# The low part of the expert activations on VectorE instead of GpSimd

### Which function is being tuned?

```python
h = h + attention(layernorm(h))
# mixture of experts: N = 5280 tokens, E = 8, top 2, hidden 512
buf = zeros((E * cap + 1, D)).at[safe].set(x_rep)      # tokens into the slots of their experts
z = 2.0 * buf
z = z * rsqrt(mean(z * z, -1, keepdims=True) + EPS) * norm_w[:, None, :]
gu = einsum('ecd,ehd->ech', z, w13)
g, u = split(gu, 2, axis=-1)
y = buf + einsum('ech,edh->ecd', silu(g) * u, w2)
out = (cw[:, None] * y_tok).reshape(N, TOP_K, Dx).sum(axis=1)
```

### Which lines change?

VectorE forms act_l, each tile at a place between its other instructions: hidden tile 0 after the second product, tile 1 after the third, tile 2 after the fourth, tile 3 behind `z_scale`. GpSimd keeps the scatter-adds alone, and counts its turns in a new semaphore.

```diff
+        adds_issued = sem("adds_issued")
...
-            def act_lows(e, c, h):
-                pool.wait_ge(act_high, e * CHUNKS * HT + (c * HT + h + 1))
-                nc.gpsimd.tensor_tensor(act_l[:, c % 2, h, :], act[:, c % 2, h, :], act_h[:, c % 2, h, :].bitcast(F32),
-                                        ALU.subtract).then_inc(act_low, 1)
-
...
             def turn3(e, first):
+                if not first:
+                    pool.wait_ge(adds_issued, e)
                 for c in range(CHUNKS):
-                    for h in range(HT):
-                        act_lows(e, c, h)
-                    if c:
-                        add_rows(e, c - 1, first)
-                add_rows(e, CHUNKS - 1, first)
+                    add_rows(e, c, first)
+                pool.engine_nop().then_inc(adds_issued, 1)
...
+            def act_lows(e, c, h):
+                v.wait_ge(act_high, e * CHUNKS * HT + (c * HT + h + 1))
+                nc.vector.tensor_tensor(act_l[:, c % 2, h, :], act[:, c % 2, h, :], act_h[:, c % 2, h, :].bitcast(F32),
+                                        ALU.subtract).then_inc(act_low, 1)
+
...
                 for c in range(CHUNKS):
                     gated(e, c, 0)
                     gated(e, c, 1)
+                    act_lows(e, c, 0)
                     if c + 1 < CHUNKS:
                         zt_l(e, c + 1)
                     elif nxt:
                         zt_l(e + 1, 0)
                     gated(e, c, 2)
+                    act_lows(e, c, 1)
                     gated(e, c, 3)
+                    act_lows(e, c, 2)
                     if c + 2 < CHUNKS:
                         z_scale(e, c + 2)
                     elif nxt:
                         z_scale(e + 1, c + 2 - CHUNKS)
+                    act_lows(e, c, 3)
                     if 0 < c < CHUNKS - 1:
                         y_rows(e, c - 1, first)
```

### What did one profiled run look like?

One profiled execution on the slowest core, in us unless ns is written; L12 is line 12 of the kernel. 1 busy time (PEld: TensorE's weight loads), 2 busy tenths in 40 slices (PEclk: granted clock), 3 DMA queues, 4 the chain that ended last, 5 costly groups with the idle time before them and its releaser, 6 DMA issues.

```text
span 2335.8 us, 58638 instructions
## 1 busy us (share of the span) xinstructions
PE 2082.9 (89%) x18574; PEld 1989.9 (85%) x18574; DVE 1546.4 (66%) x5133; ACT 1189.8 (51%) x3994; POOL 1144.6 (49%) x2150
## 2 busy tenths in 40 slices
PE   3578999999999999999999999999995789999997
PEld 3568999889899998989999899999995788888887
DVE  3445677777767777776777777767774566766663
ACT  3335555555555555555555555555552444444443
POOL 0122445445444544554454455445444376677767
PEclk9769999999999999999999999999997899999999
DMA  9476544454454445444444544444451333333322
GB/s 213 87 215 168 130 109 107 109 124 114 113 126 115 107 109 125 110 112 127 119 107 109 123 113 111 123 123 104 109 125 42 65 69 69 66 63 70 70 44 24
DMA packets 306781, 249.27 MB, mean 107 GB/s; under 512 B 86370, under 2 KB 299457, under 8 KB 306673
## 3 DMA queue, kind: packets, MB, share of 16 engines
q1 hardware_dynamic: 249660, 217.42, 37.2%
q0 software_dynamic: 41984, 19.26, 6.3%
q10 hardware_dynamic: 15093, 12.03, 1.9%
HBM read 121.53 MB, written 108.18 MB: 98 GB/s over the span
## 4 chain that ended last, share of the span: by engine, by line
issue 32%; PE 25%; POOL 18%; DVE 14%; ACT 6%; DMA 3%; POOLq 1%; ACTq 1%; SPq 0%; DVEq 0%
PE bank L1576 22%; POOL slot_rows L773 8%; POOL probs L791 3%; ACT probs L979 2%; DVE neg_max L1317 2%; DVE v_out L1231 1%; DVE zs L1498 1%; DVE o_l L1334 1%; DMA bias_raw<-in_L_attn_b_qkv 1%; DVE o_l L1335 1%; PE bank L1876 1%; POOL rs L717 1%; DVE z_row L1245 1%; PE bank L1741 1%; DVE zs L1497 1%
## 5 line engine op out<-in xcount | busy, mean ns | idle before, releaser
L791 POOL TENSOR_TENSOR probs<-probs,row_inv 83x330 f32<-83x330 f32 x256 | 187.5, 732 | 367.8 <-DVE row_inv L1321 363.2
L979 ACT ACTIVATE probs<-bank,neg_max 83x165 f32<-83x165 f32 x512 | 197.4, 390 | 273.0 <-DVE neg_max L1317 272.8
L1576 PE MATMUL bank<-pt_h,v_h 83*128 83x168 f32 (+1 forms) x1024 | 275.6, 271 | 0.0
L1576 PE MATMUL bank<-pt_l,v_h 83*128 83x168 f32 (+1 forms) x1024 | 265.1, 261 | 0.0
L1576 PE MATMUL bank<-pt_h,v_l 83*128 83x168 f32 (+1 forms) x1024 | 263.8, 261 | 0.0
L773 POOL DMA_INDIRECT slot_rows<-z_row,slot_i x128 | 220.3, 1721 | 40.3 <-issue 37.3
L872 POOL DMA_INDIRECT out_rows<-y_out,token_i x128 | 205.9, 1608 | 47.3 <-issue 39.2
L1576 PE MATMUL bank<-xt_l,wq_hb 128*128 128x166 f32 x768 | 212.6, 277 | 0.0
L1576 PE MATMUL bank<-xt_h,wq_h 128*128 128x166 f32 x768 | 211.0, 275 | 1.6 <-DVE o_l L1335 1.6
L1576 PE MATMUL bank<-xt_l,wq_h 128*128 128x166 f32 x768 | 211.1, 275 | 0.0
L1576 PE MATMUL bank<-xt_h,wq_l 128*128 128x166 f32 x768 | 210.8, 274 | 0.0
(11 more groups left out here) (248 smaller groups left out, 8211.1 us busy)
## 6 DMA issues: line engine op xcount, KB each, us to landing
v_rows<-v_out SPq DMA_DIRECT2D x128, 288.0 KB, 2.6
v_h<-v_rows SPq DMA_DIRECT2D x128, 288.0 KB, 3.9
v_l<-v_rows SPq DMA_DIRECT2D x128, 288.0 KB, 5.4
v_rows<-v_out SPq DMA_DIRECT2D x128, 240.0 KB, 3.0
q_h<-q_h SPq DMA_DIRECT2D x32, 330.0 KB, 3.5
slot_rows<-empty_row ACTq DMA_DIRECT2D x8, 1313.0 KB
zs_in<-slot_rows SPq DMA_DIRECT2D x32, 328.2 KB
up_raw<-in_L_ffn_w SPq DMA_DIRECT2D x8, 768.0 KB
```

What stands on the lines that cost most here:

```text
L791: nc.gpsimd.tensor_tensor(p, p, row_inv[:, g, :].unsqueeze(2).to_broadcast([T0, 2, S]), ALU.mult).then_inc(probs_ready, 1)
L979: last = nc.scalar.activation(probs[:, g % 3, t, 0:S], src[:, t, 0:S], ACT.Exp, bias=neg_max[:, g, t:t + 1], accum_out=row_sum[:, g, t:t + 1])
L1576: last = nc.tensor.matmul(dst, lhs, rhs, start=start and n == 0, stop=stop and n == len(pairs) - 1)
```

### How fast was the old version?

| | us |
|---|---|
| time, median of 3 runs | 2345.26 (2339.01 to 2349.66) |
| the profiled execution, time / span | 2338.04 / 2335.8 |
| TensorE products, busy | 2082.9 (89%) |
| VectorE, busy | 1546.4 (66%) |
| ScalarE, busy | 1189.8 (51%) |
| GpSimd, busy | 1144.6 (49%) |

### Did it help?

New time over old: 0.9748, so faster.

| | before | after |
|---|---|---|
| time, median | 2346.26 us (2339.01 to 2349.66) | 2286.01 us (2285.26 to 2287.70) |
| profiled execution, time / span | 2338.04 / 2335.8 us | 2285.29 / 2283.5 us |
| VectorE, busy | 1546.4 us | 1525.3 us |
| GpSimd, busy | 1144.6 us | 1011.9 us |

The time before is the median of four executions here. The ratio of the times is 0.9748, 95% interval 0.9724 to 0.9772: 60.3 us less by the medians. VectorE took over 128 subtractions and yet is busy for less time.

The account below looks back on a forecast made before the run. TensorE sets the expert stage's pace, its largest wait being for psum banks VectorE empties. Seven transitions at 7.5 us, 52, plus the tail made 57 us; 53 were kept, predicting 2292 us, range 2278 to 2314.

Parts of the forecast that it names:

- The stall: Before chunk 3's down products: z_scale lasts 5.59 us beside GpSimd's subtractions, TensorE waits 4.93 us; the change should remove it.
- The cost on VectorE: Expert stage: 128 added subtractions at 0.585 us, 75 us of work, most of it falling into VectorE's waits.
- The sum per transition: Each of seven expert transitions: 4.4 us wait, 2.6 us slow products, 0.5 us wait for zs; 52 us in all.
- slow products: The 48 down products behind TensorE's wait: 7.56 us against about 4.3 by columns; 2.6 us saved per transition.
- wait for zs: Each expert transition: a smaller wait for zs, 0.5 us to be saved.
- The rest of the wait: TensorE before chunk 3's down products: about 0.5 us remains, as y_rows of chunk 2 awaits chunk 1's scatter-adds landing.
- The tail: Last expert's chain of GpSimd adds: loses the subtractions between them, 3.73 us for three, about 5 with the fourth.
- The way to the slower side: VectorE's 75 us delay products and y_rows that TensorE needs, outweighing the gain: about 2368 us; slower given 0.03.

### Why was the prediction right, and where it was off?

The main cause: before the change VectorE stood still when z_scale, or an instruction with two operands in SBUF, met GpSimd's four subtractions. Once per expert this happened just ahead of y_rows, and TensorE then waited 4.90 to 5.07 us; the change takes the subtractions off GpSimd, and the wait fell to 0.57 to 0.67 us. This is shown from both sides. With GpSimd left to do all its subtractions, but VectorE's instructions at that place changed or moved so that none stood still there, the expert stage fell from 509.2 to 461.4 us, 47.8 of the 54.3 us that the change brought (454.9 us), and the time to 2298.6 us. With 128 subtractions put back on GpSimd for nothing in the changed kernel, the time rose from 2286.0 to 2373.2 us.

- The stall. The prediction took the 5.59 us of one z_scale instruction, beside 4.76 us of GpSimd subtractions, for the cause of TensorE's 4.93 us wait per expert, and held that it would go. After the change no such instruction takes over 0.26 us, and TensorE's wait for y_out, the tile that y_rows writes, fell from 34.6 to 5.0 us in total. Two things in the reading were off. z_scale stood in six of the seven transitions from one expert to the next; in the first it was token_f, the token numbers, that stood 2.18 us, after 3.34 us of waiting for the scatter-adds to land. And z_scale began to stand 0.77 us before the first subtraction's record, which stays unexplained.
- The cost on VectorE. It priced 128 subtractions at 0.585 us each, 75 us, and held that most would fall into VectorE's waits. One takes 0.587 us, and with them cut to 2 columns, 51 us of busy time less, the stage fell by only 2.5 us.
- The sum per transition, predicted as 4.4 us of wait, 2.6 us of slow products and 0.5 us of a wait for zs. Measured over seven transitions: 29.6, 16.3 and 4.1 us, that is 4.2, 2.3 and 0.6 us each. The slow products were a lower clock: in the transition that the prediction reads, the granted clock was 0.50 (1.2 GHz) for 6.2 us behind a pause of 4.9 us, and 1.00 (2.4 GHz) before it; after the change it is 1.00 in these products. The 2.6 us came without a working: in that transition they took 7.56 us, 3.3 us more than the 4.3 us that the prediction worked out for them by columns.
- The rest of the wait. It expected about 0.5 us, bound by the landing of the scatter-adds. The size held, the reason did not: in six of the seven transitions after the change VectorE's own work stands in the chain, the subtraction ahead of z_scale first. The adds' landing stands there in the first transition, and with the subtractions cut to 2 columns in the later one that was looked at. The chain after, in one of the six:

```profile
2150.56 0.58 DVE act_l L1519
2151.14 0.23 DVE zs L1492
```

- The tail was mis-sized. It expected 5 us less in the last expert, since four subtractions stood between two groups of adds on GpSimd. From the first add of chunk 1 to the first of chunk 2 it was 2317.89 - 2305.95 = 11.94 us before and 2265.67 - 2253.74 = 11.93 us after: GpSimd now spends the time waiting for y_out, which comes behind TensorE's products (the wait shows ahead of tick, a one-element instruction).

```profile
2260.51 0.63 POOL L676 TENSOR_TENSOR tick<-tick 1x1 f32<-1x1 f32 x1
2265.30 0.18 POOL L676 TENSOR_TENSOR tick<-tick 1x1 f32<-1x1 f32 x1 [4.16 <-DVE y_out L1530]
```

The chain before named the subtractions there because they ended last, not because nothing else would have taken their place. That the total came out all the same was partly luck: 57 us were summed and 53 kept; the stage fell by 54.3 us, 50.0 of them in the three terms above and 4.3 us that I don't assign, and the medians lie 60.3 us apart, with executions of the kernel before between 2338 and 2353 us.

- The way to the slower side, VectorE's extra work holding up the products, did not occur: in the changed kernel no wait of TensorE for act appears, while with the needless subtractions put back on GpSimd there is one, 10.9 us. Here VectorE's extra work cost little as long as it did not stand still.

The Trainium skill, page "SBUF — State Buffer", section "Who interferes with whom", says that GpSimd and VectorE share a pair of SBUF ports. It says that a tensor_scalar can run in a mode that takes this pair, but not in the form that also writes out its accumulator. It says that a VectorE instruction with two SBUF inputs contends with a GpSimd instruction that reads SBUF. The runs agree with the last two: plain z_scale, a tensor_scalar, stood for up to 5.59 us, token_f for up to 2.31 and act_l for up to 5.29 us, both with two SBUF inputs, while z_scale in the summing form kept 0.41 us beside the subtractions. That ports are what is shared, no run here shows by itself.

### What carries over to other kernels?

Where one short instruction has now and then twenty times its usual length, lay the other engines' timelines beside it: what ends with it is the suspect. Here a busy share of 49% on GpSimd hid a cost to VectorE and, through it, to TensorE. Work that moves to the busier engine can leave that engine less busy, if it removes what the engine stood still for: VectorE went from 1546.4 to 1525.3 us. Before a saving is booked from the chain of waits, look at what else would have released the same step: the four subtractions in the tail were on the chain and worth nothing.

### What did the runs show of the hardware that was not expected?

In the kernel before, VectorE did not get its turn between GpSimd's subtractions when these followed each other without a gap: one 104x64 z_scale took 5.59 us and ended with the last of the four. With 0.16 us or more between them it did: two z_scale instructions of 104x192 took 0.69 and 1.16 us. With the needless subtractions on GpSimd it once got a turn between four that lasted 4.93 us together (VectorE's own instructions between them took 0.98 to 1.27 us), so what decides it stays open.

Even very little work is hit: token_f, four columns and 0.15 us, took up to 2.31 us with z_scale in the summing form and all else as before. The scatter-adds that GpSimd issues were not seen to disturb z_scale: in the kernel before, eight of its instructions beside two such issues of 1.61 and 1.62 us took 0.23 to 0.39 us. After the change z_scale hardly meets an issue, so that kernel can't tell.
